# Two transformer layers on one core: the first expert weights' DMAs moved behind the scores, the bf16 split of q and k on TensorE, the first router cut in two

## The chip, the cores and the metric

One NeuronCore of a Trainium2 chip runs the whole program in one launch. The metric is the time of the core on the device in microseconds (us), lower is better. The kernel before was timed in three runs: 470.79, 472.50 and 472.77 us, median 472.5.

## The reference, cut to what matters

Two layers over x of 2 x 512 tokens of width 256. Each layer is norm, attention, residual, norm, experts, residual.

```
layer 0: q, k, v = x Wq^T + bq, x Wk^T + bk, x Wv^T + bv      16 heads of 16
         ctx = softmax(q k^T / 4) v;   x += ctx Wo^T + bo
         probs = softmax(x gate_w^T); the two largest of 8 experts, their weights made to sum to 1
         out = sum over the two of w * (silu(x Wg) * (x Wu)) Wd          inner width 176
         out += sigmoid(x shared_gate) * (silu(x sg) * (x su)) sd        inner width 704
layer 1: causal linear attention with a decay per head, then one of 8 experts, inner width 512
```

All is float32. The softmax of layer 0 is over 512 keys for every query and head.

## The kernel before, in words

**Tiling of the first attention.** A *unit* is one batch (b) and four of its 16 heads (g); there are UN = 8 units, u = 4 b + g. A unit has four *quarters*. `quarter_of(q)` says what is done in quarter q by every engine: the maxima of one tile of 128 queries for the four heads of unit q // 4 ("max"), the scores of one tile of keys for the unit that is LAG = 7 quarters behind ("score"), the product with v one quarter later ("pv"), the norm of a unit ("norm"), and in the first quarters v of batch 1 (quarters 0 and 1, "v"), the projections of batch 1 (quarters 2 to 5, "project") and their split (quarters 3 to 6, "split"). TensorE, VectorE, ScalarE and SyncE each have a loop `for q in range(NQ)` that reads this.

**Split of q and k.** TensorE multiplies q and k for the scores in bf16, at full precision of the result by splitting each into three bf16 parts whose six cross products stand stacked in the contraction dimension: QP and KP have six groups of 16 rows (KR = 96), and three more rows for the negated maximum. Each of the eight projections i (0 to 3 batch 0, 4 to 7 batch 1; 2 j is q, 2 j + 1 is k) goes as follows. TensorE projects into a PSUM bank (`project`, L1390). ScalarE writes the first part in bf16 with the bias (`first_part`, L766). VectorE takes bank plus bias minus first part into RES in float32 (`remainder`, L1006) and frees the bank. ScalarE converts that to the second part (`second_part`, L771). GpSimd takes RES minus the second part (`third_part`, L629). SyncE copies each part from PC to its groups of rows in QP or KP with DMAs (`move_part`, L510): 36 DMAs for i = 0 to 3 ahead of the loop (24 of 64 KB, 12 of 128 KB), then `move_pair(4, 0)`, `move_pair(4, 1)` after the maxima of unit 0 (24 of 64 KB) and `move_pair(6)` after those of unit 1 (12 of 128 KB). TensorE waits for the parts of a pair before the first maximum of the unit that needs them.

**Maxima.** VectorE reduces each bank of maxima (L1033); after a unit's fourth quarter it splits the negated maxima into three bf16 numbers (L1043 to L1046). TensorE turns them (L1476), ScalarE copies them to NMT (L803), and SyncE moves them with one DMA of 12 KB into the three last rows of QP (L550). The first scores of that unit (L1470, `negmax_loaded`) wait for this DMA.

**SyncE's queue.** It is in order. In the loop over quarters it holds, from q = BULK = 10 on, after a wait for the fourth maximum of the quarter, two of 40 *pieces*: 20 pieces of 352 KB of the first experts' weights (`ffn0_weights`, L529; the one that overlaps PC of batch 1 waits for its moves) and 20 that clear the rows of sorted_x in HBM for both expert layers (`zero_rows`, L532). In the same quarter the maxima's DMA comes after the pieces. GpSimd's scatter of either layer (`sort_rows`) waits for all 20 clearings.

**Banks.** `plan()` fixes which of the eight PSUM banks every result uses. Before the loop, v of batch 0 uses banks 4 and 5, the projections 0 to 3 banks 2 to 5, the maxima banks 0 to 2 in turn, the scores banks 3 to 5.

**First router and shared expert.** After the attention TensorE multiplies the router's logits (`router`), then the shared expert's gate and up products for chunk 0, m = 0 to 5 (`shared_expert`, all products at L1374), with `ranks(0)` (L1538, L1540) after m = 2; then m = 0 of chunk 1, the down products of chunk 0, m = 1 of chunk 1, and the tiles of sorted tokens. ScalarE applies silu (L850). VectorE runs `route(0, 2)`: softmax, the two choices, the weights (to L1135), then a wait for the ranks, then slots (L1144 to L1155), the owners of the tiles (to L1177); after it the biases for layer 1 (L1225, L1227), and only then the multiplications silu * up (L1239), which empty the banks of up. The up product of m = 0 is in bank 1, that of m = 1 in bank 3; gate of m = 4 needs bank 1 again. GpSimd scatters rows to sorted_x0 once the slots are done (L693); SyncE loads the tiles (L574) when the scatter is complete.

Of the kernel before, what the change touches and what calls it, by code (L numbers as in the profile page):

```python
# [10 lines left out]


# [26 lines left out]
FFN0_PIECES = 20  # L39
NZ = (NT0 + 1) // 2 + (NT1 + 1) // 2  # L40

# [20 lines left out]
def up_key(c, m):  # L62

    return "su" if m < FULL else "sg", c, m


# [47 lines left out]
WARM = 36  # L114
BULK = 10
TAIL_BANKS = (3, 4, 5, 0, 1, 2)
# [6 lines left out]
def proj_key(i):  # L123

    return i % 2, i // 4, i // 2 % 2
# [47 lines left out]
def plan():  # L173
# [7 lines left out]
    for pr in range(2):  # L181
        u.add(("v", 0, pr), 4 + pr)
    for q in range(NQ):
# [78 lines left out]
def two_layers(nc, d):  # L262
    uses = plan()
    ctx = ExitStack()
    with ctx:
# [47 lines left out]
        PC = [part((R3, R4)[b], (0, 11008)[b], 4, 3 * S, dt=BF16) for b in range(B)]  # L313
        RES = part(R3, 3072, 2, S)
        HS = part(R3, 0, MS, S)
# [34 lines left out]
        identity = sb("identity", [P, P])  # L350
        identity_bf = sb("identity_bf", [P, P], BF16)
        ones_bf = sb("ones_bf", [P, P], BF16)
        before_bf = sb("before_bf", [P, P], BF16)
# [55 lines left out]
        in_gate1 = sem("in_gate1")  # L409
        zeroed = sem("zeroed")  # L410
        consts = sem("consts")
# [8 lines left out]
        part2_done = sem("part2_done")  # L420
        part3_done = sem("part3_done")
        parts_moved = [sems(f"parts_moved{i}_", 2) for i in range(8)]
# [57 lines left out]
        def _(sp):  # L480
# [50 lines left out]
            def zero_rows(n, j):  # L531
                sp.dma_start(sorted_x[n][P * j:P * j + 2 * P, :].rearrange("(j p) h -> p j h", p=P),  # L532
                             blank[:, 0:(H, ROW)[n]].unsqueeze(1).to_broadcast([P, 2, (H, ROW)[n]]))\
                    .then_inc(zeroed, 16)


            pieces = [(ffn0_weights, (c,)) for c in range(FFN0_PIECES)]
            pieces += [(zero_rows, (n, j)) for n, nt in enumerate((NT0, NT1)) for j in range(0, nt, 2)]
            per_quarter = -(-len(pieces) // (4 * UN - BULK))
            for q in range(NQ):  # L540
                w = quarter_of(q)
                if "max" in w and q >= BULK:
                    wait_filled(sp, ("mx", *w["max"], 3))
                    for piece, args in pieces[per_quarter * (q - BULK):per_quarter * (q - BULK + 1)]:
                        piece(*args)
                if "negmax" in w:
# [8 lines left out]
                    if u == 1:  # L555
                        move_pair(6)

            for b in range(B):
# [47 lines left out]
        def _(pool):  # L606
# [19 lines left out]
            def third_part(i):  # L626
                pool.wait_ge(part2_done, i + 1)
                pc = PC[i // 4][:, i % 4, :]
                g.tensor_tensor(pc[:, 2 * S:3 * S], RES[:, i % 2, :], pc[:, S:2 * S],  # L629
                                ALU.subtract).then_inc(part3_done, 1)  # L630
# [48 lines left out]
            g.tensor_scalar(nslopes_col[:], slopes_col[:], -1.0, None, ALU.mult).then_inc(iotas, 1)  # L679
            for i in range(4, 8):  # L680
                third_part(i)

            for i in range(4):
# [3 lines left out]
            def sort_rows(n, topk):  # L687

                pool.wait_ge(slots_done, n + 1)
                pool.wait_ge(zeroed, 16 * NZ)  # L690
# [42 lines left out]
        def _(act):  # L733
# [46 lines left out]
            second_part(3)  # L780
            take_xt(0, 1)
            s.activation(unread[:], eps[:], ACT.Exp)
            for q in range(NQ):
                w = quarter_of(q)
                if "score" in w:
                    u, kt = w["score"]
                    for h in range(4):
                        i = 16 * u + 4 * kt + h
                        bank = wait_filled(act, ("s", u, kt, h))
                        if i >= NPT:  # L790
# [14 lines left out]
                if "split" in w:  # L805
                    second_part(w["split"])
                if "project" in w:
# [134 lines left out]
        def _(dve):  # L942
# [55 lines left out]

            def remainder(i):

                qk, b, m = proj_key(i)
                dve.wait_ge(part1_done, i + 1)
                if i >= 2:
                    dve.wait_ge(part3_done, i - 1)
                bank, _ = uses.at["qk", i]
                v.scalar_tensor_tensor(RES[:, i % 2, :], ps[:, bank, :], bias_col[:, qk, m:m + 1],  # L1006
                                       PC[b][:, i % 4, 0:S], ALU.add, ALU.subtract).then_inc(drained[bank], 1)

            def take_v(b, pr):
# [10 lines left out]
            for b in range(B):  # L1020
                normalise(0, b)
            dve.wait_ge(in_bias, 16)
            for i in range(4):
                remainder(i)
            for pr in range(2):
                take_v(0, pr)
            for q in range(NQ):
# [8 lines left out]
                if "max" in w and qt == 3:  # L1036
# [9 lines left out]
                    v.tensor_tensor(nm[:, 32:48], nres[:], nm[:, 16:32], ALU.subtract).then_inc(negmax_done, 1)  # L1046
                if "split" in w:
                    remainder(w["split"])
                if "norm" in w:
# [19 lines left out]

            def route(n, topk):  # L1070

# [67 lines left out]
                chosen_of[n] = chosen  # L1139
                bank = wait_filled(dve, ("rank", n))  # L1140
                rank = ps[:, bank, 0:T * E].rearrange("p (t e) -> p t e", t=T)
# [80 lines left out]
            normalise_pairs(1, "o")  # L1222
            route(0, 2)
            for e in range(2):
                link(v.reduce_sum(half[:, e:e + 1], block_diag[:, e:HP:2, 0], AX.X))  # L1225
            for e in range(2):
                ins = v.tensor_scalar(half_bias[:, e, :], bias_col[:, 2, :], half[:, e:e + 1], None, ALU.mult)  # L1227
                if e == 0:
                    link(ins)
            ins.then_inc(halves_made, 1)  # L1230
            def shared_expert(c, ms=range(MS)):
# [15 lines left out]
                for pr in range(2):  # L1247
# [5 lines left out]
                    ins.then_inc(drained[bank], 1)  # L1253
            shared_expert(0)
            shared_expert(1, range(EARLY))
            expert_tiles(0, NT0, I0, bufs0)
            shared_expert(1, range(EARLY, MS))
# [87 lines left out]

            route(1, 1)
            expert_tiles(1, NT1, I1, bufs1)
# [3 lines left out]
        def _(pe):  # L1351
# [29 lines left out]
            def project(i, kts=range(KT)):  # L1381
# [33 lines left out]
            for kt in range(KT):  # L1415
                wait_drained(pe, ("xt", 0, 0, kt))
            for i in range(4):
# [8 lines left out]

            for pr in range(2):
                project_v(0, pr)

# [8 lines left out]
            for q in range(NQ):  # L1438
                w = quarter_of(q)
                if "max" in w:  # L1440
# [403 lines left out]
```

## Time and profile before

| | us |
|---|---|
| median of three runs | 472.5 |
| the profiled execution, time on the device | 476.57 |
| its span, first to last instruction | 474.8 |
| TensorE busy (matmul) | 434.5 (92%) |
| VectorE busy | 241.8 (51%) |
| ScalarE busy | 170.2 (36%) |
| GpSimd busy | 91.8 (19%) |
| mean granted clock of TensorE | 0.978 of 2.4 GHz |
| first attention, in the profiled execution | 24 to 166 |
| first router and shared expert | 166 to 214 |

Times in the profile are from the span's start. "Busy" of an overlapped multiplication includes the end of its pipe, so starts are compared rather than ends. A group marked x2 is two instructions whose busy times overlap, with their joint busy time. The number in square brackets is the idle time of the engine just ahead, and what ended it; "issue" means that the profile shows no releaser. SPq is SyncE's queue of DMA issues.

### The profile page before, as it was taken

What the parts mean: (1) busy time and instruction counts of PE and PEld (TensorE: products, weight loads), DVE (VectorE), ACT (ScalarE), POOL (GpSimd) and SP (SyncE); (2) the same over time, 40 slices, a digit from 0 to 9 for tenths busy, and PEclk for the clock granted to TensorE, in tenths of its full rate; (3) what the DMA queues carried; (4) which work ended last, traced back from release to release, by engine and by line L of the source; (5) the groups of instructions that cost most, each with busy time, mean ns of one, the idle gap of its engine ahead of it and who ended that gap; (6) DMA issues with size and microseconds to landing.
All of it is one profiled execution on the core that took longest, in us unless ns stands there. A gap on an engine that the chain in (4) does not pass through costs nothing.

```text
span 474.8 us, 6790 instructions
## 1 busy us (share of the span) xinstructions
PE 434.5 (92%) x2287; PEld 251.9 (53%) x2287; DVE 241.8 (51%) x552; ACT 170.2 (36%) x351; POOL 91.8 (19%) x102
## 2 busy tenths in 40 slices
PE   7998894999999897999999998989989899999994
PEld 5553221333422553476777747566756746666663
DVE  5499882887572446112222217876694513333331
ACT  2604672777479440103343381422013031111110
POOL 2595000000000003720000057330000511111112
PEclk9999997999999989899999999999999999999998
DMA  6259598654540001428995133260000262211000
GB/s 201 72 114 122 114 130 319 221 190 139 205 150 3 1 1 51 171 88 275 324 313 185 56 99 102 78 300 1 1 1 1 108 243 67 58 56 44 12 17 0
DMA packets 33432, 55.01 MB, mean 116 GB/s; under 512 B 5493, under 2 KB 22135, under 8 KB 33272
## 3 DMA queue, kind: packets, MB, share of 16 engines
q1 hardware_dynamic: 30504, 47.23, 34.6%
q0 software_dynamic: 2896, 7.36, 4.6%
q8 instruction: 20, 0.33, 0.3%
q14 instruction: 12, 0.10, 0.1%
HBM read 32.55 MB, written 16.54 MB: 103 GB/s over the span
## 4 chain that ended last, share of the span: by engine, by line
PE 75%; DVE 12%; issue 3%; DMA 3%; ACT 2%; SPq 2%; POOL 1%; POOLq 0%; DVEq 0%; ACTq 0%
PE ps L1374 49%; DVE MX L1033 5%; PE ps L1489 5%; PE ps L1470 3%; PE ps L1435 3%; PE ps L1591 2%; DMA R<-NMT 2%; PE ps L1390 2%; PE ps L1561 2%; PE ps L1685 2%; SPq L510 2%; PE ps L1360 1%; PE ps L1708 1%; PE ps L1497 1%; PE ps L1704 1%
## 5 line engine op out<-in xcount | busy, mean ns | idle before, releaser
L1374 PE MATMUL ps<-R 128*128 (+1 forms) x520 | 155.9, 444 | 2.2 <-DVE R L1239 1.8
L1374 PEld LDWEIGHTS ps<-R 128*128 128x128 f32 x520 | 94.0, 190 | 38.0 <-issue 26.4
L1033 DVE TENSOR_REDUCE MX<-ps 128x1 f32<-128x512 f32 x128 | 79.8, 683 | 14.9 <-PE ps L1435 14.9
L796 ACT ACTIVATE R<-ps 128x512 f32<-128x512 f32 x128 | 67.0, 603 | 32.3 <-PE ps L1470 32.1
L1192 DVE TENSOR_TENSOR R<-ps,R 128x176 f32<-128x176 f32 (+1 forms) x38 | 18.2, 480 | 90.0 <-PE ps L1374 49.7
L693 POOL DMA_INDIRECT sorted_x<-rows_all,slot x24 | 24.1, 1002 | 202.0 <-DVE slot L1155 195.3
L1470 PE MATMUL ps<-R 99*128 99x512 bf16 x128 | 46.4, 388 | 9.0 <-DMA R<-NMT 7.6
L1435 PE MATMUL ps<-R 96*128 96x512 bf16 x128 | 48.1, 388 | 4.3 <-DVE MX L1033 2.7
L1374 PE MATMUL ps<-XT,R 128*128 128x512 f32 x88 | 43.6, 652 | 3.2 <-DVE R L1239 3.2
L870 ACT ACTIVATE R<-ps 128x176 f32<-128x176 f32 (+1 forms) x38 | 16.3, 428 | 65.2 <-PE ps L1374 65.1
L1489 PE MATMUL ps<-R 128*32 128x512 f32 x256 | 34.5, 612 | 0.6 <-ACT R L796 0.6
L1435 PEld LDWEIGHTS ps<-R 96*128 96x128 bf16 x128 | 12.4, 98 | 39.0 <-DVE MX L1033 16.5
L1374 PEld LDWEIGHTS ps<-XT,R 128*128 128x128 f32 x88 | 18.1, 209 | 25.2 <-issue 21.0
L702 POOL DMA_INDIRECT R<-sorted_y,slot x16 | 15.5, 971 | 75.7 <-DMA sorted_y<-R 71.2
L726 POOL DMA_INDIRECT out<-R,target x15 | 14.8, 984 | 72.8 <-DVE R L1207 67.0
L858 ACT ACTIVATE R<-ps 128x256 f32<-128x256 f32 x38 | 14.4, 381 | 32.1 <-PE ps L1561 19.0
L1470 PEld LDWEIGHTS ps<-R 99*128 99x128 bf16 x128 | 12.3, 99 | 24.1 <-DMA R<-NMT 8.1
L1374 PE MATMUL ps<-W,XT 128*128 128x256 f32 x96 | 22.7, 382 | 0.9 <-DVE rows_all L959 0.9
L1293 DVE TENSOR_TENSOR R<-ps,R 128x2048 f32<-128x2048 f32 x8 | 18.3, 2287 | 7.9 <-PE ps L1685 7.9
L1374 PEld LDWEIGHTS ps<-W,XT 128*128 128x128 f32 x96 | 17.8, 190 | 5.2 <-issue 1.5
L1197 DVE COPY R<-ps 128x256 f32<-128x256 f32 (+1 forms) x38 | 19.9, 524 | 0.4 <-PE ps L1591 0.4
L1239 DVE TENSOR_TENSOR R<-ps,R 128x512 f32<-128x512 f32 (+1 forms) x12 | 8.0, 689 | 20.9 <-ACT R L850 11.3
(195 smaller groups left out, 473.4 us busy)
## 6 DMA issues: line engine op xcount, KB each, us to landing
R<-in_ffn SPq DMA_DIRECT2D x16, 512.0 KB, 5.1
R<-in_ffn SPq DMA_DIRECT2D x20, 352.0 KB, 6.0
sorted_x<-blank SPq DMA_DIRECT2D x8, 514.0 KB, 3.8
R<-in_gate SPq DMA_DIRECT2D x1, 4096.0 KB, 14.6
R<-sorted_x SPq DMA_DIRECT2D x15, 257.0 KB, 2.7
R<-R SPq DMA_DIRECT2D x48, 64.0 KB, 2.7
R<-R SPq DMA_DIRECT2D x24, 128.0 KB, 6.1
sorted_x<-blank SPq DMA_DIRECT2D x12, 256.0 KB, 2.5
```

The lines of the kernel that those rows point to most:

```text
L693: g.indirect_dma_start(sorted_x[n], bass.IndirectOffsetOnAxis(ap=slot[:, k, t:t + 1], axis=0), rows_all[:, t, 0:(H, ROW)[n]], None).then_i ...
L702: g.indirect_dma_start(bufs0[6][:, i, :], None, sorted_y, bass.IndirectOffsetOnAxis(ap=slot[:, k, t:t + 1], axis=0))\
L796: s.activation(PT[:, i % NPT, :], ps[:, bank, :], ACT.Exp, scale=1.0 / HD ** 0.5)\
L870: ins = s.activation(sg[:, j % 2, :], ps[:, bank, 0:hw], ACT.Silu)
L1033: v.reduce_max(MX[:, u, h, qt:qt + 1], ps[:, bank, :], AX.X).then_inc(drained[bank], 1)
L1192: v.tensor_tensor(hh[:, j % 2, 0:hw], up, sg[:, j % 2, 0:hw], ALU.mult).then_inc(drained[bank], 1)
L1197: v.tensor_copy(ht[:, j % 2, 0:w], ps[:, bank, 0:w]).then_inc(drained[bank], 1)
L1293: v.tensor_tensor(PD[:, n % 2, :], ps[:, 0:SCORE_BANKS, :].rearrange("p k i -> p (k i)"), DT.rearrange("p h i -> p (h i)"), ALU.mult).then ...
L1374: ins = t_.matmul(out, lhsT, rhs, start=n == 0, stop=n == len(pairs) - 1, **kw)
L1435: t_.matmul(ps[:, bank, :], QP[b][0:KR, 4 * g + h, tok(qt)], KP[b][0:KR, 4 * g + h, :], start=True, stop=True).then_inc(filled[bank], 1)
L1470: t_.matmul(ps[:, bank, :], KP[b][0:KR + 3, 4 * g + h, tok(kt)], QP[b][0:KR + 3, 4 * g + h, :], start=True, stop=True).then_inc(filled[ban ...
L1489: ins = t_.matmul(ps[32 * h:32 * h + 32, 6, :], VA[:, TB * b + kt, col:col + 32], PT[:, (16 * u + 4 * kt + h) % NPT, :], start=kt == 0, st ...
```

## The change

**Weights.** BULK is 12. The pieces are the 20 weights and the 12 clearings of sorted_x0, spread evenly over the 27 quarters from 12 to 38 that have scores. In each, SyncE first sends the maxima's DMA if there is one, then waits for the fourth score of the quarter and sends one or two pieces. The eight clearings of sorted_x1 come after the loop. `zeroed` becomes two semaphores, so each scatter waits for its own clearings.

**Split.** A bf16 matrix minus_bf is minus the identity. `take_off(i, k)` multiplies part k of projection i by it and accumulates into the projection's bank, so the bank holds the rest; ScalarE reads the next part from the bank with the bias (`next_part`). RES, `remainder`, `second_part` and `third_part` are gone; the bank is freed by the third part. In the loop the two `take_off` of a split follow the first and the second pair of maxima, ahead of the projection's half. ScalarE does the split ahead of the maxima's copy. v of batch 0 goes to banks 0 and 1. GpSimd makes minus_bf, and sets the constant rows of KP (7 us) after all rows are normalised instead of after the third part of i = 3.

**Router.** `route` becomes `choose` (to the weights) and `place` (from the ranks on). For layer 0 VectorE does the multiplications m = 0 and 1 of the shared expert between them, and the biases for layer 1 after the second one of chunk 1. For layer 1 they stand together as before.

```diff
-BULK = 10
+BULK = 12
-        u.add(("v", 0, pr), 4 + pr)
+        u.add(("v", 0, pr), pr)
...
-                sp.wait_ge((part1_done, part2_done, part3_done)[k], i + 1)
+                if k < 2:
+                    sp.wait_ge((part1_done, part2_done)[k], i + 1)
+                else:
+                    wait_drained(sp, ("qk", i))
...
-            pieces += [(zero_rows, (n, j)) for n, nt in enumerate((NT0, NT1)) for j in range(0, nt, 2)]
-            per_quarter = -(-len(pieces) // (4 * UN - BULK))
+            pieces += [(zero_rows, (0, j)) for j in range(0, NT0, 2)]
+            paced = [q for q in range(BULK, NQ) if "score" in quarter_of(q)]
             for q in range(NQ):
                 w = quarter_of(q)
-                if "max" in w and q >= BULK:
-                    wait_filled(sp, ("mx", *w["max"], 3))
-                    for piece, args in pieces[per_quarter * (q - BULK):per_quarter * (q - BULK + 1)]:
-                        piece(*args)
                 if "negmax" in w:
...
+                if q in paced:
+                    wait_filled(sp, ("s", *w["score"], 3))
+                    k = paced.index(q)
+                    for piece, args in pieces[k * len(pieces) // len(paced):(k + 1) * len(pieces) // len(paced)]:
+                        piece(*args)
+            for j in range(0, NT1, 2):
+                zero_rows(1, j)
...
+            g.tensor_scalar(minus_bf[:], identity[:], -1.0, None, ALU.mult).then_inc(minus_made, 1)
...
-            for i in range(4):
-                third_part(i)
-            pool.wait_ge(part3_done, 4)
+            pool.wait_ge(consts, 5)
+            pool.wait_ge(xn_done, T)
...
-            def second_part(i):
-                wait_drained(act, ("qk", i))
-                s.activation(PC[i // 4][:, i % 4, S:2 * S], RES[:, i % 2, :], ACT.Copy).then_inc(part2_done, 1)
+            def next_part(i, k):
+
+                qk, b, m = proj_key(i)
+                act.wait_ge(taken_off[k - 1], i + 1)
+                bank, _ = uses.at["qk", i]
+                s.activation(PC[b][:, i % 4, S * k:S * k + S], ps[:, bank, :], ACT.Identity,
+                             bias=bias_col[:, qk, m:m + 1]).then_inc(part2_done if k == 1 else drained[bank], 1)
...
-            for i in range(4):
-                first_part(i)
-                if i:
-                    second_part(i - 1)
-            second_part(3)
+            first_part(0)
+            first_part(1)
+            for k in (1, 2):
+                for i in range(2):
+                    next_part(i, k)
+            first_part(2)
+            first_part(3)
+            for k in (1, 2):
+                for i in range(2, 4):
+                    next_part(i, k)
             take_xt(0, 1)
...
+                if "split" in w:
+                    for k in (1, 2):
+                        next_part(w["split"], k)
                 if "negmax" in w:
...
-            shared_expert(0)
+            routed = choose(0, 2)
+            shared_expert(0, range(2))
+            place(0, 2, routed)
+            shared_expert(0, range(2, MS))
             shared_expert(1, range(EARLY))
...
+            def take_off(i, k):
+
+                bank, _ = uses.at["qk", i]
+                pe.wait_ge((part1_done, part2_done)[k], i + 1)
+                t_.matmul(ps[:, bank, :], minus_bf[:], PC[i // 4][:, i % 4, S * k:S * k + S], start=False, stop=True,
+                          skip_group_check=True).then_inc(taken_off[k], 1)
...
-            for i in range(4):
-                project(i)
+            project(0)
+            project(1)
+            pe.wait_ge(minus_made, 1)
+            take_off(0, 0)
+            project(2, (0,))
+            take_off(1, 0)
+            project(2, (1,))
+            take_off(0, 1)
+            take_off(1, 1)
+            project(3)
             transposes(0, 1)
+            take_off(2, 0)
+            take_off(3, 0)
...
-            for pr in range(2):
-                project_v(0, pr)
+            project_v(0, 0)
+            take_off(2, 1)
+            take_off(3, 1)
+            project_v(0, 1)
...
                             maxima(u, qt, (2 * half, 2 * half + 1))
+                            if "split" in w:
+                                take_off(w["split"], half)
```

## Rows read from the trace of the kernel before

**Rows 1.** The page: the chain that ended last, shares by engine.

```profile
PE 75%; DVE 12%; issue 3%; DMA 3%; ACT 2%; SPq 2%; POOL 1%; POOLq 0%; DVEq 0%; ACTq 0%
```

**Rows 2.** That chain in order of time: start, length, what; around 70 us.

```profile
69.35 8.54 DMA R<-NMT
```

**Rows 3.** Timeline, SyncE's queue and TensorE, 56 to 83 us.

```profile
56.14 0.76 SPq L550 DMA_DIRECT2D R<-NMT  x1
...
58.41 0.39 PE L1470 MATMUL ps<-R 99*128 99x512 bf16 x1 [0.59 <-DMA R<-NMT]
...
61.04 0.39 PE L1435 MATMUL ps<-R 96*128 96x512 bf16 x1
...
77.94 0.61 PE L1470 MATMUL ps<-R 99*128 99x512 bf16 x1 [6.97 <-DMA R<-NMT]
...
82.46 0.39 PE L1435 MATMUL ps<-R 96*128 96x512 bf16 x1
```

**Rows 4.** Windows: stretch, length, busy by engine, granted clock, DMA share, GB/s.

```profile
36.20:46.00 9.80, 7.47 (x47) 3.46 (x46) 9.80 (x18) 3.89 (x7) 5.28 (x10) 1.00 1.16 121
...
78.00:82.00 4.00, 4.00 (x15) 1.02 (x15) 2.56 (x6) 2.39 (x4) 0.00 (x0) 0.51 0.64 222
```

**Rows 5.** Line L510, the four moves issued from 62.1 to 64.4 us.

```profile
DMA to landing us min/median/max: 7.2/7.6/7.7
```

**Rows 6.** Line L510, the three moves issued from 35.7 to 37.0 us.

```profile
DMA to landing us min/median/max: 7.7/8.8/9.1
```

**Rows 7.** Timeline, the start and quarters 0 to 7, 14 to 46 us.

```profile
14.17 23.44 SPq L510 DMA_DIRECT2D R<-R  x36
...
15.34 0.69 ACT L766 ACTIVATE R<-ps,bias_col 128x512 bf16<-128x512 f32 x1 [1.20 <-PE ps L1390]
...
23.95 0.59 PE L1435 MATMUL ps<-R 96*128 96x512 bf16 x2 [0.89 <-issue]
...
32.72 1.02 PE L1390 MATMUL ps<-XT,W 128*128 128x512 f32 x2
...
34.01 1.02 PE L1390 MATMUL ps<-XT,W 128*128 128x512 f32 x2
...
36.18 0.75 DVE L1006 SCALAR_TENSOR_TENSOR R<-ps,bias_col,R 128x512 f32<-128x512 f32 x1
...
39.39 0.86 SPq L550 DMA_DIRECT2D R<-NMT  x1
...
42.94 2.48 DVE L1033 TENSOR_REDUCE MX<-ps 128x1 f32<-128x512 f32 x4
...
43.91 0.95 PE L1409 MATMUL ps<-identity_bf 128*128 128x128 bf16 x14
...
46.02 0.38 PE L1470 MATMUL ps<-R 99*128 99x512 bf16 x1 [0.95 <-issue]
```

**Rows 8.** Timeline, first router and shared expert, 182 to 214 us.

```profile
181.98 3.68 PE L1374 MATMUL ps<-XT,R 128*128 128x512 f32 x8
...
182.23 0.22 DVE L1144 TENSOR_TENSOR W<-ps,steps 128x64 f32<-128x64 f32 x1 [3.38 <-PE ps L1540]
...
188.87 11.68 PE L1374 MATMUL ps<-XT,R 128*128 128x512 f32 x20 [3.21 <-DVE R L1239]
...
200.38 10.52 PE L1374 MATMUL ps<-R 128*128 128x256 f32 x48
...
206.85 8.06 SPq L574 DMA_DIRECT2D R<-sorted_x  x5
...
214.18 0.60 PE L1561 MATMUL ps<-identity,R 128*128 128x128 f32 x4
```

**Rows 9.** Windows in the router and the shared expert, columns as in rows 4.

```profile
173.00:178.00 5.00, 5.00 (x11) 2.21 (x11) 3.71 (x18) 2.75 (x6) 0.00 (x0) 0.66 0.02 3
...
189.00:195.00 6.00, 6.00 (x8) 2.58 (x9) 1.70 (x3) 1.70 (x3) 4.52 (x5) 0.53 0.76 278
```

**Rows 10.** Line L574, the load of the first tile at 206.9 us.

```profile
DMA to landing us min/median/max: 2.1/2.1/2.1
```

More of the change, by code:

```diff
@@ L13 @@
+from collections import namedtuple
 from contextlib import ExitStack
@@ L39 @@
 FFN0_PIECES = 20
-NZ = (NT0 + 1) // 2 + (NT1 + 1) // 2
+NZ = ((NT0 + 1) // 2, (NT1 + 1) // 2)
 KR = 6 * HD
@@ L64, in up_key @@
     return "su" if m < FULL else "sg", c, m
+Routed = namedtuple("Routed", "lg one eq pos cnt tiles ends base own_of own_f slot_f")
 class Uses:
@@ L313, in two_layers @@
         PC = [part((R3, R4)[b], (0, 11008)[b], 4, 3 * S, dt=BF16) for b in range(B)]
-        RES = part(R3, 3072, 2, S)
         HS = part(R3, 0, MS, S)
@@ L351, in two_layers @@
         identity_bf = sb("identity_bf", [P, P], BF16)
+        minus_bf = sb("minus_bf", [P, P], BF16)
         ones_bf = sb("ones_bf", [P, P], BF16)
@@ L409, in two_layers @@
         in_gate1 = sem("in_gate1")
-        zeroed = sem("zeroed")
+        zeroed = sems("zeroed", 2)
         consts = sem("consts")
@@ L420, in two_layers @@
         part2_done = sem("part2_done")
-        part3_done = sem("part3_done")
+        minus_made = sem("minus_made")
+        taken_off = sems("taken_off", 2)
         parts_moved = [sems(f"parts_moved{i}_", 2) for i in range(8)]
@@ L533, in zero_rows @@
                              blank[:, 0:(H, ROW)[n]].unsqueeze(1).to_broadcast([P, 2, (H, ROW)[n]]))\
-                    .then_inc(zeroed, 16)
+                    .then_inc(zeroed[n], 16)
             pieces = [(ffn0_weights, (c,)) for c in range(FFN0_PIECES)]
-            pieces += [(zero_rows, (n, j)) for n, nt in enumerate((NT0, NT1)) for j in range(0, nt, 2)]
-            per_quarter = -(-len(pieces) // (4 * UN - BULK))
+            pieces += [(zero_rows, (0, j)) for j in range(0, NT0, 2)]
+            paced = [q for q in range(BULK, NQ) if "score" in quarter_of(q)]
             for q in range(NQ):
                 w = quarter_of(q)
-                if "max" in w and q >= BULK:
-                    wait_filled(sp, ("mx", *w["max"], 3))
-                    for piece, args in pieces[per_quarter * (q - BULK):per_quarter * (q - BULK + 1)]:
-                        piece(*args)
                 if "negmax" in w:
@@ L624, in _ @@
             g.memset(part(R2, 0, T * VS), 1.0).then_inc(consts, 1)
[L626 to L630, printed above, removed]
-            for i in range(4):
-                third_part(i)
-            pool.wait_ge(part3_done, 4)
+            pool.wait_ge(consts, 5)
+            pool.wait_ge(xn_done, T)
             for b in range(B):
@@ L679, in _ @@
             g.tensor_scalar(nslopes_col[:], slopes_col[:], -1.0, None, ALU.mult).then_inc(iotas, 1)
-            for i in range(4, 8):
-                third_part(i)
             for i in range(4):
@@ L689, in sort_rows @@
                 pool.wait_ge(slots_done, n + 1)
-                pool.wait_ge(zeroed, 16 * NZ)
+                pool.wait_ge(zeroed[n], 16 * NZ[n])
                 for t in range(T):
@@ L804, in _ @@
                         .then_inc(drained[bank], 1)
-                if "split" in w:
-                    second_part(w["split"])
                 if "project" in w:
@@ L997, in normalise_pairs @@
                     scale_rows(n, 1, pr)
[L999 to L1007, printed above, removed]
             def take_v(b, pr):
@@ L1021, in _ @@
                 normalise(0, b)
-            dve.wait_ge(in_bias, 16)
-            for i in range(4):
-                remainder(i)
             for pr in range(2):
@@ L1046, in _ @@
                     v.tensor_tensor(nm[:, 32:48], nres[:], nm[:, 16:32], ALU.subtract).then_inc(negmax_done, 1)
-                if "split" in w:
-                    remainder(w["split"])
                 if "norm" in w:
@@ L1068, in _, with choose @@
                         add_output(0, ("o", 0, pr))
-            def route(n, topk):
+            def choose(n, topk):
                 nt = (NT0, NT1)[n]
@@ L1139, in route, with place @@
                 chosen_of[n] = chosen
+                return Routed(lg, one, eq, pos, cnt, tiles, ends, base, own_of, own_f, slot_f)
+            def place(n, topk, r):
+                nt = (NT0, NT1)[n]
+                lg, one, eq, pos, cnt, tiles, ends, base, own_of, own_f, slot_f = r
                 bank = wait_filled(dve, ("rank", n))
@@ L1222, in _ @@
             normalise_pairs(1, "o")
[L1223 to L1230, printed above, removed]
             def shared_expert(c, ms=range(MS)):
@@ L1253, in shared_expert @@
                     ins.then_inc(drained[bank], 1)
-            shared_expert(0)
+            routed = choose(0, 2)
+            shared_expert(0, range(2))
+            place(0, 2, routed)
+            shared_expert(0, range(2, MS))
             shared_expert(1, range(EARLY))
+            for e in range(2):
+                link(v.reduce_sum(half[:, e:e + 1], block_diag[:, e:HP:2, 0], AX.X))
+            for e in range(2):
+                ins = v.tensor_scalar(half_bias[:, e, :], bias_col[:, 2, :], half[:, e:e + 1], None, ALU.mult)
+                if e == 0:
+                    link(ins)
+            ins.then_inc(halves_made, 1)
             expert_tiles(0, NT0, I0, bufs0)
@@ L1343, in _ @@
             normalise_pairs(3, "op")
-            route(1, 1)
+            place(1, 1, choose(1, 1))
             expert_tiles(1, NT1, I1, bufs1)
@@ L1416, in _ @@
                 wait_drained(pe, ("xt", 0, 0, kt))
-            for i in range(4):
-                project(i)
+            project(0)
[8 more added lines that the diff above has]
+            project(3)
             transposes(0, 1)
+            take_off(2, 0)
+            take_off(3, 0)
             def project_v(b, pr, es=range(2)):
```

## The prediction

> **What bounds the kernel now.** I read the shares of the chain that ended last first: TensorE holds 75% of it, so what counts is the time in which TensorE stands still or runs at half clock [rows 1]. I then took that chain in order of time through the first attention. The longest piece that is not TensorE is one small DMA, the maxima of unit 2: 8.54 us from its issue to its landing [rows 2]. The timeline shows both sides of it. TensorE idles 6.97 us before the first scores of unit 2 at 77.94. The same step of unit 1 had waited 0.59 [rows 3]. The windows then show the granted clock at half level (0.51, that is 1.2 GHz) from 78 to 82 [rows 4]. From the first score of a quarter to the first maximum of the next takes 61.04 - 58.41 = 2.63 us at 2.4 GHz and 82.46 - 77.94 = 4.52 at 1.2 [rows 3]: 1.9 us lost to the clock.
>
> Why was that DMA late? The last moves of parts ahead of it landed 7.2 to 7.7 us after issue [rows 5], so the queues were behind before any expert weight, and SyncE put six pieces of 352 KB between those moves and the maxima (BULK = 10, two a quarter), and issued the maxima only at 69.35. The moves would have been down by 64.4 + 7.7 = 72.1; the pieces account for the rest up to 77.9. An earlier instance shows the moves alone: issued up to 37.0, landing 7.7 to 9.1 us later, about 46.1 [rows 6], and the first score of unit 0 starts at 46.02 after 0.95 us of waiting that the view gives to nobody [rows 7]. I take that wait to be for the maxima of unit 0, issued at 39.39 behind them.
>
> The second place is the first router. TensorE has rank and m = 3 done by 185.4 and idles 3.21 us until 188.87, for a bank that VectorE empties after the whole of route [rows 8]. The clock is at 0.53 from 189 to 195 [rows 9]. The 20 passes from 188.87 to the multiplications of the shared down weights at 200.38 take 11.5 us; at the 0.43 us of a pass before it (3.68 us for 8, less the pipe's end) they would take 8.6.
>
> **The start, part by part.** Removed: four remainders and four conversions of ScalarE ahead of quarter 0, four more in quarters 3 to 6, and all third parts on GpSimd. Added: 16 bf16 multiplications 128 x 512 (two for each of eight projections), one conversion from PSUM more on ScalarE for each, and one small GpSimd operation. The multiplication by minus_bf is not in the trace. The nearest row is the maximum: 0.60 us for two overlapped, of which the pipe's end is 0.38, so 0.22 each [rows 7]. Bounds: 0.22 if its waits are met, 0.22 + 0.9 if it waits for a conversion (0.69 on ScalarE [rows 7] and two handovers). TensorE's accumulation costs nothing beside it.
>
> Before quarter 0 the eight cost 1.8 us on TensorE, which waited 0.89 at the end [rows 7], so the first maximum slips by 0.9, from 23.95 to 24.85. The moves don't change there: 36 in 23.44 us from 14.17, 0.65 each, so SyncE's issue is the limit, and the parts come no later than their turn. The v products now use banks 0 and 1, which the maxima also use: the second maximum waits until VectorE has added v, another 0.9. So VectorE starts its maxima 1.8 late, hides none of it in quarters 0 to 2, then saves 0.75 in each of four quarters.
>
> From quarter 3 on TensorE takes over as the bound. Half a quarter with a projection is 34.01 - 32.72 = 1.29, a quarter 2.58; before, VectorE's four maxima (2.48) and a remainder (0.75) hid that in 3.05 [rows 7]. Now add 0.44 for two multiplications, and a wait: the first part of a projection is read only once it ends, 0.9 after it, and TensorE has two maxima (0.44) to do meanwhile, so 0.45 more. Quarter 5 has 0.35 more, as ScalarE copies the maxima of unit 0 first; quarter 6 has its warming multiplications, 0.95 less the pipe's end, some 0.8 a half, which VectorE's maxima covered before and don't now. Sum of quarters 3 to 6: 3.5 + 3.5 + 3.9 + 3.4 = 14.3. Starting from 34.2 or so, the first score is at 48.8, not 46.02: +2.8. Lower bound 0 (nothing can start before the queues are down at 46.1), upper bound +3.5 (every multiplication waits in full).
>
> The maxima of unit 0 are issued at 42.1 (39.39 + 2.7), behind them 24 moves of 0.65: 43.0 to 58.6. GpSimd's gaps in them are gone, which I leave in. The maxima of unit 1 land 58.6 + 2.3 = 60.9 (56.14 to 58.41 now [rows 3]), where TensorE comes at 48.8 + 11.8 = 60.6. Unit 1 starts at 60.9: **+2.5**.
>
> **The weights.** With BULK = 12 and the pieces behind the scores of their quarter, none is ahead of unit 2's maxima: only 12 moves, issued from 59.4 to 67.2, the last down at 66.5 + 7.7 = 74.2 [rows 5]. The maxima land by 74.3. TensorE needs them 12.6 after 60.9 (70.97 - 58.41), at 73.5. Unit 2 starts at 74.3 instead of 77.94 with 0.8 us of idling instead of 6.97, and the 1.9 of the clock goes too: attention as a whole -3.6 - 1.9 = **-5.5**. Later units have three quarters of lead and one or two pieces ahead, so no wait; the last weight lands by about quarter 29, long before the shared expert at 166. The clearing of sorted_x1, eight DMAs now at about 155, passes SyncE's queue when nothing else is in it until 187; GpSimd waits for sorted_x0 alone. All that costs nothing.
> Would it help if the small DMA could overtake the moves? The Trainium skill (DMA: Bandwidth & Descriptors, Queues, rings and completion order) says that a completion increment lands only after every earlier write of that DMA engine. By that rule the 0.8 us stays; without it the sum would be 0.8 us lower. Rows 5 and 6, in which landings grow with the queue, agree with the rule.
>
> **The first router.** VectorE idles 3.38 us between choosing and the ranks at 182.23 [rows 8]. Two multiplications of 0.65 fit there: their inputs are ready at 178.9 and they end at 180.2, so the ranks, the slots and the scatter keep their times. Banks 1 and 3 are then empty early, and TensorE runs on: m = 4 and 5, the first of chunk 1, 48 down passes, the second of chunk 1. The next bank at risk (0, su of m = 3) is empty at 188.3, needed at 190.6. So -3.2 - 2.9 = -6.1, and TensorE comes to the first tile at 208.1, not 214.18. There the tile isn't in yet: SyncE loads it at 206.85, after the last scatter [rows 8], and it lands 2.1 us later [rows 10], at 209.0. So 5.2 of 6.1 is kept: **-5.2**. One us of idling did not lower the clock before 46.02 (1.00 from 36.2 to 46 [rows 4]). The half-bias operations now stand ahead of VectorE's first tile product, which comes 2.8 us after the tile's start; they are hidden by that.
>
> **Sum.** -5.5 - 5.2 = -10.7, say -11 with the gaps of the move queue that I left in. The profiled execution took 476.6 us (span 474.8, 1.8 around it), 4.1 above the median of 472.5; the terms are its own. I take them off the median: **461.5 us**. If those 4.1 us are part of the long wait, the gain in the timed runs is 7, and the time 465.5.
>
> **Rivals.**
> *The start is free* (0.10): TensorE was ahead of VectorE by banks in quarters 2 to 5, and if the waits hide, unit 0 starts at 46.1. Then -5.5 - 2.5 - 5.2: 459.
> *TensorE's clock stays low in the router* (0.08): its clock had fallen to 0.66 at 173 to 178 without a long idle time [rows 9], so it may fall behind the ranks too, or after the wait for the first tile: 2.9 back, 464.4. Against it: 1.00 from 182 on in the trace until the idling.
> *The moves alone hold unit 2's maxima* (0.08): then 6.97 + 1.9 stay and the start adds 2.5; only the router gains, 5.2 - 2.5 = 2.7: 469.8, on the edge of the same. Against it: 46.1 in rows 6 and 7, where moves alone had cost 0.95.
> *Slower: half clock over the start* (0.06). The new waits cut TensorE's stream in each quarter from 3 to 6. If the granted clock falls to 1.2 GHz from 25 to 49, some 18 us of work doubles: 461.5 + 18 = 479.5. It decides the sign from about 11 us of such work on. Against it, 36.2 to 46 has TensorE idle for 2.3 of 9.8 us at 1.00 [rows 4].
> The Trainium skill (TensorE: Matmul & The Clock Gate, A second HAM failure mode: psum-queue depth-cycling) tells of a bf16 kernel, 512 columns, where frequent short idle times between banks made the clock swing; this rival is that rule applied here.
>
> **How the numbers follow.** My forecast has 0.68. A measurement here tells 0.5%, 2.4 us, from no change. Faster: 0.68 + 0.10 + 0.08 and 0.03 of the third rival, 0.89; same 0.05; slower 0.06. The range takes the start at 0 (459) and less 2.5 for gains in the scatter that I can't see, and on the other side 465.5 and 2 for the start at its upper bound: 456.5 to 467.5. Outside are the last two rivals and tails.
>
> **What would show it.** In the profile after: the first score at 48 to 49 and quarters 3 to 6 of 3.4 us with VectorE waiting for TensorE; unit 2's first score after a wait under 1.5 us with clock 1.00 behind it; no idle time of TensorE around the ranks, clock 1.00 there, and about 1 us of waiting for the first loaded tile; the rest of the span unchanged. A wait of several us before unit 2, or a clock near 0.5 before 50, would prove me wrong.

## The result, and the profile after

In the five runs on record beside the prediction the changed kernel took 467.5 us in the median (466.1 to 468.2), the kernel before 472.8 (470.8 to 477.5). The ratio is 0.986, 95% interval [0.982, 0.990]: faster by 5 us in the medians, 5 to 9 by the interval, so a gain clear of the noise but under 2%. I had said 461.5, and 465.5 for one case; 467.5 is the very upper edge of my range. All medians and intervals are of executions within 1.5% of the fastest of their kernel, which leaves out one of after_c (471.99 us). The profiled execution took 467.67 us (span 465.9), close to its median; that of the kernel before, 476.57, lay 4 above its own.

The start in the timeline of TensorE (start, length, instruction, idle time ahead and its releaser):

```profile
24.92 0.38 PE L1459 MATMUL ps<-R 96*128 96x512 bf16 x1
...
34.99 0.39 PE L1403 MATMUL ps<-R,minus_bf 128*128 128x512 bf16 x1 [0.35 <-ACT R L768]
...
36.51 0.38 PE L1403 MATMUL ps<-R,minus_bf 128*128 128x512 bf16 x1
...
42.39 0.39 PE L1403 MATMUL ps<-R,minus_bf 128*128 128x512 bf16 x1 [0.40 <-ACT R L768]
...
48.59 0.38 PE L1496 MATMUL ps<-R 99*128 99x512 bf16 x1
...
61.27 0.39 PE L1496 MATMUL ps<-R 99*128 99x512 bf16 x1 [0.72 <-DMA R<-NMT]
...
75.26 0.39 PE L1496 MATMUL ps<-R 99*128 99x512 bf16 x1 [1.42 <-DMA R<-NMT]
...
77.89 0.39 PE L1459 MATMUL ps<-R 96*128 96x512 bf16 x1
```

The first of the two new multiplications of a quarter waits 0.35 to 0.40 us for ScalarE, the second not at all, and each takes 0.22 to 0.23 of TensorE's stream (35.22, the next start, less 34.99). The first score of unit 0 is at 48.59, 2.57 later than in [rows 7], and no wait stands before it any more: TensorE is now the bound there. Unit 2 starts at 75.26 after 1.42 us of waiting, where it was 77.94 after 6.97 [rows 3], and the step behind it takes 2.63 us, at full clock. SyncE's queue shows why:

```profile
41.85 0.86 SPq L554 DMA_DIRECT2D R<-NMT  x1
...
58.81 0.76 SPq L554 DMA_DIRECT2D R<-NMT  x1
59.62 7.71 SPq L518 DMA_DIRECT2D R<-R  x12
67.38 0.74 SPq L554 DMA_DIRECT2D R<-NMT  x1
68.17 9.15 SPq L537 DMA_DIRECT2D R<-in_ffn  x4
```

The maxima of unit 2 (67.38) now stand right behind the twelve moves and ahead of all weights. They still take 7.8 us to land, as the moves do.

The router and the first tiles, TensorE and VectorE:

```profile
175.77 12.26 PE L1379 MATMUL ps<-XT,R 128*128 128x512 f32 x28
187.87 10.52 PE L1379 MATMUL ps<-R 128*128 128x256 f32 x48
198.23 3.60 PE L1379 MATMUL ps<-XT,R 128*128 128x512 f32 x8
202.64 0.44 PE L1587 MATMUL ps<-identity,R 128*128 128x128 f32 x2 [0.81 <-DMA R<-sorted_x]
203.70 0.44 PE L1587 MATMUL ps<-identity,R 128*128 128x128 f32 x2 [0.62 <-DMA R<-sorted_x]
204.78 2.03 PE L1379 MATMUL ps<-R 128*128 x4 [0.64 <-issue]
```

```profile
174.38 1.29 DVE L1234 TENSOR_TENSOR R<-ps,R 128x512 f32<-128x512 f32 x2
175.95 0.23 DVE L1147 TENSOR_TENSOR W<-ps,steps 128x64 f32<-128x64 f32 x1 [0.29 <-PE ps L1566]
```

The windows of the same stretch (busy by engine, granted clock, DMA share, GB/s):

```profile
176.00:188.00 12.00, 12.00 (x29) 5.31 (x29) 6.65 (x23) 2.38 (x4) 6.98 (x7) 1.00 0.44 153
...
202.00:204.70 2.70, 0.88 (x4) 0.40 (x4) 1.24 (x5) 0.77 (x2) 0.00 (x0) 1.00 0.66 195
204.70:209.50 4.80, 4.72 (x14) 3.00 (x15) 0.34 (x1) 0.85 (x3) 0.00 (x0) 0.64 1.00 315
```

The two multiplications fill VectorE's wait for the ranks (3.38 us in [rows 8], 0.29 now), and TensorE runs through. Then it stands before the first two tiles, for 2.1 us with the gap after them, and the clock falls to its lower level: 0.64 over 4.80 us is some 1.7 us lost.

### The profile page after: what moved, and what is told of

It reads as the page before. It is cut to its first block, busy times and chain, and to the rows that moved or that the text cites. A ratio compares the mean times of both kernels' runs of the same rounds, so it can differ in the third digit from the quotient of the medians.

```text
span 465.9 us, 6808 instructions
## 1 busy us (share of the span) xinstructions
PE 433.8 (93%) x2303; PEld 252.4 (54%) x2303; DVE 236.3 (51%) x544; ACT 176.1 (38%) x359; POOL 83.1 (18%) x95
## 4 chain that ended last, share of the span: by engine, by line
PE 71%; DVE 10%; DMA 5%; POOL 5%; issue 5%; ACT 3%; SPq 1%; POOLq 0%; DVEq 0%; ACTq 0%
PE ps L1379 42%; PE ps L1515 5%; POOL sorted_x L695 5%; DVE MX L1032 4%; PE ps L1395 3%; PE ps L1496 3%; PE ps L1459 3%; PE ps L1617 2%; DMA R<-NMT 2%; PE ps L1587 2%; PE ps L1711 2%; PE ps L1365 1%; PE ps L1734 1%; DMA sorted_x<-rows_all,slot 1%; DMA R<-sorted_x 1%
## 5 line engine op out<-in xcount | busy, mean ns | idle before, releaser
L1459 PE MATMUL ps<-R 96*128 96x512 bf16 x128 | 47.1, 382 | 2.6 <-DVE MX L1032 1.3
L1496 PE MATMUL ps<-R 99*128 99x512 bf16 x128 | 45.4, 380 | 2.6 <-DMA R<-NMT 2.1
L1379 PE MATMUL ps<-XT,R 128*128 128x512 f32 x88 | 38.8, 595 | 0.0
L1379 PEld LDWEIGHTS ps<-XT,R 128*128 128x128 f32 x88 | 16.5, 190 | 18.7 <-issue 18.6
L1395 PE MATMUL ps<-XT,W 128*128 128x512 f32 x32 | 18.2, 676 | 0.7 <-issue 0.7
```

The source lines that it names most:

```text
L1379: ins = t_.matmul(out, lhsT, rhs, start=n == 0, stop=n == len(pairs) - 1, **kw)
L1395: ins = t_.matmul(ps[:, bank, :], w[kt], XT[:, kt, S * b:S * b + S], start=kt == 0, stop=kt == KT - 1)
L1459: t_.matmul(ps[:, bank, :], QP[b][0:KR, 4 * g + h, tok(qt)], KP[b][0:KR, 4 * g + h, :], start=True, stop=True).then_inc(filled[bank], 1)
L1496: t_.matmul(ps[:, bank, :], KP[b][0:KR + 3, 4 * g + h, tok(kt)], QP[b][0:KR + 3, 4 * g + h, :], start=True, stop=True).then_inc(filled[ban ...
```

## The experiments

One execution differs from the next by 2 to 6 us here, in stretches at half clock that come and go. So beside the medians I use distances between two events of the same profile, all read from starts in TensorE's timeline (an asterisk: TensorE ran at half clock in a part of the stretch; (1): one execution only). "Router" is the first multiplication of the router's logits, "ranks" the first of the ranks:

| kernel | median us | projections to first maximum | to first score | to unit 2's score | first score to router | ranks to layer 1's projections |
|---|---|---|---|---|---|---|
| before | 472.8 | 14.34* | 22.07 | 31.92 | 118.76* | 117.14* |
| rep_before | 470.9 (1) | 12.56 | 22.43 | 31.82* | 119.48* | 114.34 |
| only_bulk12 | 469.4 (1) | 14.26* | 21.86 | 29.04 | 117.05* | 114.34 |
| only_weights | 464.4 | 12.55 | 21.85 | 26.94 | 111.97 | 114.31 |
| changed | 467.5 | 15.39* | 23.67 | 26.67 | 111.68 | 114.43* |
| after_again | 467.5 | 15.20* | 23.67 | 26.65 | 113.20* | 114.47* |
| after_c | 466.3 | 14.69* | 23.67 | 26.56 | 111.56 | 114.60* |
| old_split | 462.1 | 13.98* | 22.48 | 25.99 | 111.01 | 113.96* |
| old_split_b | 463.9 | 12.53 | 22.03 | 26.57 | 113.07* | 113.89* |
| no_router | 466.3 | 15.46* | 23.68 | 26.65 | 113.21* | 113.03 |
| split_late | 468.9 | 13.00 | 22.66 | 28.32 | 114.84* | 114.51* |
| moves_u2 | 468.5 | 15.17* | 23.67 | 24.73 | 110.39 | 114.60* |
| early3 | 466.4 | 14.68* | 23.68 | 25.80 | 110.83 | 112.61 |
| best | 463.7 | 14.35* | 21.85 | 24.89 | 110.68 | 112.55 |

From layer 1's projections to the end it is 175.8 to 176.3 us in eleven of the fourteen profiles; split_late (178.0), early3 and best (176.5) had a stretch at half clock there (for split_late 0.53 from 354 to 361 us). From the router to the ranks it is 15.26 us, or 16.96 with a stretch at half clock, in kernels of every kind.

**rep_before.** No edit: the kernel before, profiled a second time.

> The kernel before, unchanged, profiled a second time: its first profiled execution took 476.6 us against a median of 472.5. Theory A (the long wait varies): an execution near 472 us has the first scores of unit 2 about 4 us earlier than 77.94, that is a wait of some 3 us in place of 6.97, or the same wait without the half clock behind it. Theory B (the difference lies elsewhere): the scores of unit 2 start at 77.9 again and the 4 us are missing in the router or in the expert tiles.

It took 470.88 us. The long wait is there again: 6.57 us before unit 2 at 75.92, with half clock during and behind it (0.50 from 72 to 80). That rules out theory A. What is missing are stretches at half clock elsewhere. The 20 passes behind the idle time around the ranks, and their windows:

```profile
185.98 8.85 PE L1374 MATMUL ps<-XT,R 128*128 128x512 f32 x20 [3.22 <-DVE R L1239]
```

```profile
186.00:190.00 4.00, 4.00 (x10) 1.85 (x11) 2.10 (x4) 1.79 (x3) 2.94 (x4) 1.00 0.92 349
```

The same idle time (3.21 in [rows 8], 3.22 here), but 8.85 us at 1.00 against 11.68 with 0.53 [rows 9]. The first projections take 7.11 against 9.13 us, and router to ranks 15.26 against 16.96. Theory B holds in that the difference lies elsewhere, though partly at the start, which it hadn't named: 2.8 + 2.0 + 1.7 us of the first profile were clock that this execution didn't lose. It gave some of that back: its first score waited 1.33 us instead of 0.95, half clock stood behind that wait (0.54 and 0.60 from 44 to 48), and from the first score to the router it took 0.7 us more.

**only_weights, only_bulk12.** The first part of the change alone, and of that only one line:

```diff
-BULK = 10
+BULK = 12
```

> The kernel before with the first part of the change alone (pieces behind the scores from quarter 12, clearings of the second sorted buffer after the loop). Theory: the start stays at 46.0, the maxima of unit 2 are issued right after the 12 moves at about 65, and land about 72, so unit 2 starts about 72 after a wait of 1 to 2 us at full clock: 5 to 8 us faster than before. Rival (the moves alone hold the maxima): no more than 2 us faster, with a wait of over 5 us still in the profile.

> The kernel before with BULK = 12 alone: pieces two a quarter ahead of the maxima's DMA, but two quarters later. Theory (what counts is what stands ahead of unit 2's maxima in the queue): two pieces remain ahead instead of six, so unit 2 waits 2.5 to 4 us instead of 6.6 to 7. Rival (it is the place behind the scores that matters): the wait stays over 5 us.

With the whole part, 464.4 us, ratio 0.983 [0.977, 0.988] to before: below the changed kernel's median, though on another chip. The 8.8 us between its median and that of the kernel before on its chip (473.3) are a little above the 5 to 8 expected. The wait before unit 2 is 1.28 us. With the one line it is 3.36, with two pieces ahead:

```profile
64.90 1.09 SPq L529 DMA_DIRECT2D R<-in_ffn  x2
66.04 0.78 SPq L550 DMA_DIRECT2D R<-NMT  x1
```

```profile
74.20 0.61 PE L1470 MATMUL ps<-R 99*128 99x512 bf16 x1 [3.36 <-DMA R<-NMT]
```

Six pieces ahead, 7; two, 3.4; none, 1.3. So it is what stands ahead of the maxima in the queue: the theory of each of the two runs holds, and neither rival. From the first score to the router the part is worth 6.8 to 7.5 us.

**old_split, old_split_b, after_again, after_c.** The changed kernel with the split of before in place of `take_off` and `next_part` (and banks 4 and 5 for v); and the changed kernel itself beside others.

```diff
-                              take_off(w["split"], half)
...
+                if "split" in w:
+                    remainder(w["split"])
```

> The changed kernel with the split of q and k as it was before (VectorE, ScalarE, GpSimd), the weights and the router as in the change. Theory: the split on TensorE costs 2.6 us at the first scores and about as much after unit 2, so this kernel is 2 to 3 us faster than the changed one (about 465 against 467.5). Rival: the queue of moves sets unit 2's start, whichever engine splits, and the two are within 1 us.

> The changed kernel with the split as before, a second time, on the same chip as the next one. Theory: 3.5 to 5 us faster than the changed kernel beside it (462 to 464). Rival (the first comparison was across chips and clocks): within 2 us of it.

> The changed kernel, unchanged, beside the next three on one chip. Theory (the gain and its parts are those of the first profile): about 467, first scores near 48.6, a wait of 1 to 2 us before unit 2, waits of 0.8 and 0.6 us for the first two tiles with half clock for some 4 us behind them. Rival (these low clocks are a matter of one execution, as behind the ranks in the kernel before): the same waits, but full clock behind them.

> The changed kernel again, as the partner of the one before: 466 to 468.5 by the theory, 2 us or less above its partner by the rival.

Without the split on TensorE: 462.1 us, ratio 0.976 [0.970, 0.982] to before; the second time, on one chip with the changed kernel, 463.9 against 466.3, a difference of 2.5. The 5.4 us to the 467.5 of the first comparison were taken on different chips. Distances say where: 1.2 to 1.8 us less from the first maximum to the first score, and 0.5 (both at full clock at the start: 12.5 against 13.0 in split_late) to 1.1 before it. From there to unit 2 there is no difference beyond 0.7, and behind the ranks it is 0.5 to 0.7. So the split on TensorE does cost time, as the first theory said, and about 2 to 3.5 us of it. The second time the difference lies between the theory's 3.5 to 5 and the rival's 2. after_again has about the waits of the first profile (1.74 us before unit 2, 0.88 and 0.59 before the tiles), and half clock behind those of the tiles again: its theory holds, not its rival.

**split_late.** `take_off` behind the projection's half, where it needn't wait for ScalarE.

```diff
                             maxima(u, qt, (2 * half, 2 * half + 1))
-                            if "split" in w:
-                                take_off(w["split"], half)
...
                                 keep_warm(("s", 0, 0, 0), 14)
+                            if "split" in w:
+                                take_off(w["split"], half)
```

> The changed kernel with each multiplication by minus_bf behind the projection's half instead of ahead of it in quarters 3 to 6. Theory (TensorE waits 0.35 to 0.40 us in each of four quarters for ScalarE's first part): those waits vanish, the first score comes at 47.0 instead of 48.6, and the whole is 1.5 us faster. Rival (the queue of moves sets unit 0 and unit 2): the first score moves but unit 2's does not, and the time is the same within 0.5 us.

The first score comes 1.0 us sooner after the first maximum, and the gain is gone at once:

```profile
58.63 0.39 PE L1496 MATMUL ps<-R 99*128 99x512 bf16 x1 [2.09 <-DMA R<-NMT]
...
72.90 0.39 PE L1496 MATMUL ps<-R 99*128 99x512 bf16 x1 [1.71 <-DMA R<-NMT]
```

Unit 1 waits 2.09 us instead of 0.72, unit 2 comes 50.98 us after the first maximum against 50.34. The rival holds as to the place: at that point the queue of 36 moves and three maxima is the bound, not TensorE. The median, 468.9, is 1.4 above after_again on its chip, where the rival had said within 0.5; the executions of the two overlap (466.8 to 468.9, 466.0 to 470.7).

**moves_u2.** The last moves behind unit 2's maxima.

```diff
-                    if u == 1:
+                    if u == 2:
                         move_pair(6)
```

> The changed kernel with the twelve 128 KB moves of the last pair sent after the maxima of unit 2 instead of those of unit 1. Theory (these moves, ahead of the maxima in the DMA queues, are what is left of unit 2's wait): the wait of 1.42 us is gone and the time is 1.4 us less, unless the maxima of unit 3 now wait behind moves and weights. Rival: the maxima are late for another reason, and a wait of over 1 us stays before unit 2.

No wait before unit 2 (73.40, 24.73 after the first score instead of 26.67). Unit 3, whose maxima now stand behind the moves, waits 0.47 us, which it didn't before:

```profile
86.58 0.39 PE L1496 MATMUL ps<-R 99*128 99x512 bf16 x1 [0.47 <-DMA R<-NMT]
```

First score to router takes 1.3 us less than in the changed kernel. The median, 468.5, doesn't show it; its four runs span 465.2 to 470.5.

**no_router.** The router in one piece again; the half-bias operations stay behind.

```diff
-            routed = choose(0, 2)
-            shared_expert(0, range(2))
-            place(0, 2, routed)
-            shared_expert(0, range(2, MS))
+            place(0, 2, choose(0, 2))
+            shared_expert(0)
```

> The changed kernel with the first router in one piece again, ahead of all multiplications of the shared expert. Theory: TensorE idles 3.2 us again behind the ranks and runs at half clock after it, and the wait for the first tile is gone; what the change keeps of the router is about 3 to 4 us, so this kernel takes about 471. Rival (the scatter alone sets the first tile and the low clock behind it eats the rest): less than 1.5 us slower than the changed kernel.

It took 466.3 us, not 471: the rival holds, and more than holds.

```profile
183.12 8.85 PE L1377 MATMUL ps<-XT,R 128*128 128x512 f32 x20 [1.93 <-DVE R L1234]
```

TensorE idles 1.93 us there, at full clock behind it, and not at all before the tiles. From the ranks to layer 1 it takes 113.03, the changed kernel 114.43, only_weights 114.31. So moving the half-bias operations gives 1.3 us (3.21 to 1.93), and cutting the router in two takes that away again.

**early3.** One pair of products of the shared expert ahead of the tiles instead of behind them.

```diff
-EARLY = 2
+EARLY = 3
```

> The changed kernel with EARLY = 3: one more pair of products of the shared expert (3.4 us of TensorE work) ahead of the expert tiles instead of behind them. Theory (the first router gains nothing because TensorE comes to the tiles before the scatter lets them be loaded): the two waits of 1.4 us together, the issue gaps and the half clock behind them vanish, 2.5 us faster than the changed kernel. Rival (TensorE has no slack elsewhere, the waits were too small to matter): within 1 us of it.

```profile
196.12 7.03 PE L1379 MATMUL ps<-XT,R 128*128 128x512 f32 x16
202.98 0.60 PE L1587 MATMUL ps<-identity,R 128*128 128x128 f32 x4
```

```profile
203.00:209.00 6.00, 5.61 (x27) 3.70 (x26) 2.38 (x8) 2.21 (x7) 0.00 (x0) 1.00 0.72 228
```

No wait before the tiles, full clock, 1.8 us less from the ranks to layer 1. Later TensorE waits for VectorE's last products of the shared expert, 3.50 us against 1.78 in the changed kernel:

```profile
273.62 10.60 PE L1379 MATMUL ps<-R 128*128 128x256 f32 x48 [3.50 <-DVE R L1234]
```

```profile
277.55 10.60 PE L1379 MATMUL ps<-R 128*128 128x256 f32 x48 [1.78 <-DVE R L1234]
```

So most of the idle time before the tiles (2.1 us) only moved there, and the 1.8 us gained are about the clock's 1.7. That shows what ate the router's gain. In the medians it is 1.1 us against after_again on the same chip, inside the scatter of both.

**best.** The split of before, weights and router of the change, EARLY = 3, and the moves behind unit 2's maxima.

> Weights and router as in the change, the split of q and k as before, EARLY = 3, and the last pair's moves after unit 2's maxima. Theory (each part keeps what it gave by itself: split undone 4 us, EARLY = 3 1.8 us, moves 1.3 us, off 467.5): about 460 to 461, under both kernels, no wait before unit 2 and none before the tiles. Rival (the gains overlap, since they share SyncE's queue or the scatter): no better than the kernel with the split undone alone.

463.7 us, ratio 0.977 [0.973, 0.981] to before, below the changed kernel (466.3 on that chip), but 0.2 from old_split_b and above the 460 to 461 that I expected. The profile shows what was wanted: no wait before unit 2 nor before the tiles (one of 0.63 us at unit 3), 112.55 us from the ranks on, clock 1.00 from 14 to 240 us. With slower first projections than old_split_b (9.30 us against 7.10) its span is still 460.8 against 461.9. In the times the rival can't be excluded.

## Why the prediction was right or wrong

Of the three parts of the change the first, the order of the weights' DMAs, brought the gain. The second, the split on TensorE, cost 2 to 3.5 us, about as forecast. The third, the router, brought nothing against the second profile of the kernel before, where 5.2 us were forecast.

**The start, +2.5.** Right in kind and size: first maximum 24.92 (24.85 forecast), first score 48.59 (48.8; the four quarters as written, from 34.2 on, add up to 48.5), maxima of unit 0 issued at 41.85 (42.1), unit 1 at 61.27 (60.9). The multiplication costs 0.22, its wait 0.35 to 0.40 (0.45). As a distance it is 0.5 to 1.1 and 1.2 to 1.8 us.

**The weights, -5.5 with the start in it.** Unit 2 at 75.26 after 1.42 (74.3 after 0.8), router 4.5 sooner. The mechanism was shown by three lengths of queue; that the rest of the wait is the moves, by moves_u2. On its own this part did no worse than the whole change (ratio to before 0.983 [0.977, 0.988] against 0.986 [0.982, 0.990]). The 1.9 us of half clock were gone in this profile; in after_again, old_split_b, no_router and split_late waits of 1.57 to 1.74 us had half clock behind them again (113.2 against 111.6), so this gain is not safe.

**The router, -5.2.** This is the step that failed. Three things in it: the first tile did come after about 1 us of waiting (0.81), as said. But, first, the 2.9 us of half clock that I took off belonged to one execution, not to the idle time of 3.2: rep_before, only_bulk12 and only_weights had the same idle time (3.21 or 3.22) without it. Second, I looked at the first tile's landing only; the second waits 0.62 more, and a gap of 0.64 follows. Third, I wrote that 1 us of idling did not lower the clock, from one row; the gaps before the tiles stood ahead of half clock in all seven profiles that had them (three gaps in five of them, two of 0.8 and 0.6 in old_split and old_split_b), at a price of some 1.7 us. Net, from the ranks on, the change is worth 2.7 us against the first profile and nothing (114.43 to 114.34) against the second. Against the second profile that is 3.2 us of idling gone, 2.1 new, and 1.7 of clock lost, with a later wait of 0.34 gone too. The rival of 0.08, the clock staying low in the router, had the right place (after the wait for the first tile); its price, 2.9, was above the 1.7 that the clock cost there, and it didn't question the base. (m = 3 ends at 188.87 - 3.21 = 185.66, not 185.4; no term hangs on that.)

**The base.** The sum was made on an execution 4.1 us above the median and taken off the median. Of the forecast 10.7, the profiles show 8.9 (465.9 against 474.8: +1.1 and +1.6 at the start, -7.1 to the router, -1.7 to the ranks, -2.7 from there). The -1.7 was no term of mine: it is a stretch at half clock that the first profile happened to have. Against rep_before they show 3.2. The terms at half clock were both in the 4.1 and in the gain, so part of them was counted where an execution at the median has less to give; how much less, two profiles can't say. I had named this for the long wait, which was in fact in both executions; it was the other dips that differed. So 465.5 came nearer than 461.5 by luck, and that the time still falls at the edge of the range owes more to the range's width than to the sum: 11 us were forecast, 5 came.

**The rivals.** The start was not free. The moves alone did not hold unit 2 for 7 us. The clock stayed at 1.00 in the quarters 3 to 6, in all three profiles of the changed kernel, with all their short waits. The Trainium skill (TensorE: Matmul & The Clock Gate, A second HAM failure mode: psum-queue depth-cycling) tells of frequent short idle times between banks that make the clock swing; the trace doesn't bear it out for these quarters (0.35 to 0.40 us of waiting each, granted clock 1.00). The 12 KB transfer of unit 2's maxima lands 7.8 us after its issue, with the moves ahead of it; that agrees with the rule of the Trainium skill (DMA: Bandwidth & Descriptors, Queues, rings and completion order) that a completion is reported only after the earlier writes of the same DMA engine.

## What to carry to other kernels

A short transfer that the critical engine needs should be issued ahead of bulk and of large copies in its queue: here every two pieces ahead cost about 2 us (1.3, 3.4 and 7 us of waiting with none, two and six). Before a bubble (idle time of the critical engine) is filled, look at what is due next and whether it can be there sooner: filled bubbles in front of a fixed event (a scatter's end) only move, and several small waits can be dearer than one. And profile the base twice: a stretch at half clock that only one execution has is nothing that a change can win.

## What the runs showed that I had not expected

The same idle time ends differently: 3.2 us around the ranks left the clock at 0.53 once and at 1.00 three times; the waits of 1.57, 1.71, 1.73 and 1.74 us before unit 2 had half clock behind them, that of 1.59 in after_c had not, nor had those of 1.28, 1.34 and 1.42. Before unit 0 a wait of 1.33 had it (rep_before) and one of 1.31 had not (old_split). And the 1.7 us between router and ranks were lost in four profiles (before, only_weights, after_again, moves_u2) with no wait over 0.25 us ahead of them:

```profile
171.28 1.95 PE L1374 MATMUL ps<-r0w,XT 128*128 128x9 f32 x16 [0.25 <-ACT XT L753]
173.09 8.81 PE L1374 MATMUL ps<-XT,R 128*128 128x512 f32 x16
```

What decides it these runs don't settle. The very first projections took 9.13 us for 16 passes in one profile of the kernel before and 7.11 in the other, 8.80 and 7.10 in the two with the old split. Such stretches make up most of the 5.7 us between the two profiles of the kernel before.
